# Splitting an encoder layer's second weights in four parts between the chunks of the layer's first step

## The diff under test

The split of W2 for layers 1 to 5 moves from between two layers into the first step of the layer, in four parts of 128x512: on ScalarE a part follows the rectified chunks 1, 2, 3 and 4, and on GpSimd a part follows `hid_low` of the same chunks. Layer 0's split stays where it was, also in four parts. The semaphores of the split count four per layer. The first two of a layer's six looped steps are written out, so that the first one can differ, and SyncE's loop over the layers is unrolled. SyncE still loads the weights of layer l once all parts of layer l - 1 are split.

```diff
+SPLITS = 4
...
             def six_steps(l):
-                with eng.Fori(0, 3) as p:
+
+                step(8 * l + 1, 32 * l + 4, 1, 2, l, l, 4 * l + 2, layer_begin=l > 0)
+                step(8 * l + 2, 32 * l + 8, 0, 3, l, l, 4 * l + 2)
+                with eng.Fori(1, 3) as p:
                     step(8 * l + 2 * p + 1, 32 * l + 8 * p + 4, 1, 2 * p + 2, l, l, 4 * l + p + 2)
                     step(8 * l + 2 * p + 2, 32 * l + 8 * p + 8, 0, 2 * p + 3, l, l, 4 * l + p + 2)
...
                 step(8 * l + 8, 32 * l + 32, 0, 1, l + 1, l, 4 * l + 5, layer_end=True)
-                split(8 * l + 8, 32 * l + 32, l + 1)
...
-            with sp.Fori(1, LAYERS) as l:
+            for l in range(1, LAYERS):
...
-                sp.wait_ge(w2_hi_ready, l)
-                sp.wait_ge(w2_lo_ready, l)
+                sp.wait_ge(w2_hi_ready, SPLITS * l)
+                sp.wait_ge(w2_lo_ready, SPLITS * l)
                 weights(l)
...
-            def split_w2(l):
-
-                pool.wait_ge(w2_hi_ready, l + 1)
-                pool.tensor_tensor(w2_lo[:, :, :], w2_raw[:, :, :], w2_hi[:, :, :].bitcast(F32),
+            def split_w2(l, part):
+                pool.wait_ge(w2_hi_ready, SPLITS * l + part + 1)
+                sl = slice(KF // SPLITS * part, KF // SPLITS * (part + 1))
+                pool.tensor_tensor(w2_lo[:, sl, :], w2_raw[:, sl, :], w2_hi[:, sl, :].bitcast(F32),
                                    ALU.subtract).then_inc(w2_lo_ready, 1)
...
                 for f in range(KF):
                     hid_low(t, f)
+                    if layer_begin and f - 1 in range(SPLITS):
+                        split_w2(lf, f - 1)
...
-            schedule(pool, start, step, lambda u, t, l: split_w2(l))
+            schedule(pool, start, step)
...
-            def split_w2(l):
+            def split_w2(l, part):
+
                 act.wait_ge(w2_in, 16 * l + 16)
-                act.activation(w2_hi[:, :, :], w2_raw[:, :, :], ACT.Copy).then_inc(w2_hi_ready, 1)
+                sl = slice(KF // SPLITS * part, KF // SPLITS * (part + 1))
+                act.activation(w2_hi[:, sl, :], w2_raw[:, sl, :], ACT.Copy).then_inc(w2_hi_ready, 1)
...
                 for f in range(KF):
                     if ffn:
                         relu(t, f, lf)
+                    if layer_begin and f - 1 in range(SPLITS):
+                        split_w2(lf, f - 1)
...
-            def split(u, t, l):
-                act.wait_ge(ff_ps, t)
-                split_w2(l)
-
-            schedule(act, start, step, split)
+            schedule(act, start, step)
...
             def down(t, i, lf):
                 if i == 0:
                     pe.wait_ge(hid_lo_ready, 2 * t)
-                    pe.wait_ge(w2_lo_ready, lf + 1)
+                    pe.wait_ge(w2_lo_ready, SPLITS * (lf + 1))
```

More of the change, by code:

```diff
@@ L158, in encoder, with schedule @@
         w2_hi_ready, w2_lo_ready = sem("w2_hi_ready"), sem("w2_lo_ready")
-        def schedule(eng, start, step, split):
+        def schedule(eng, start, step):
             start()
@@ L268, in _ @@
             sp.wait_ge(w1_lo_ready, 2 * LAYERS)
-            sp.wait_ge(w2_hi_ready, LAYERS)
-            sp.wait_ge(w2_lo_ready, LAYERS)
+            sp.wait_ge(w2_hi_ready, SPLITS * LAYERS)
+            sp.wait_ge(w2_lo_ready, SPLITS * LAYERS)
             for dst, name in zip(both.attn_raw, ("wq", "wk", "wv")):
@@ L355, in first_step, with step @@
                 gather(7, (3,))
-                split_w2(0)
-            def step(u, t, par, b, la, lf, n, attn=True, ffn=True, prep=True, layer_end=False):
+                for part in range(SPLITS):
+                    split_w2(0, part)
+            def step(u, t, par, b, la, lf, n, attn=True, ffn=True, prep=True, layer_begin=False, layer_end=False):
                 if not ffn:
@@ L716, in step @@
                         add_positions(later)
-            schedule(dve, start, step, lambda u, t, l: None)
+            schedule(dve, start, step)
         @block.tensor
@@ L887, in start @@
                     less_max(-1, -4, c)
-            schedule(pe, start, step, lambda u, t, l: None)
+            schedule(pe, start, step)
 HEADS, HD, HALF = 16, 16, 32
```

## The computation

```python
for l in range(L):                                   # L = 6, D = 256, DF = 1024
    scores = jnp.einsum('btd,bsd->bts', h, h) * scale
    probs = jax.nn.softmax(scores, axis=-1)
    mha = jnp.einsum('bts,bsd->btd', probs, h)
    h1 = layernorm(h + mha, ln1_g[l], ln1_b[l])
    ff = jnp.maximum(h1 @ W1[l] + b1[l], 0.0) @ W2[l] + b2[l]
    h = layernorm(h1 + ff, ln2_g[l], ln2_b[l])
```

## Where the time went without the edit

| | |
|---|---|
| median of 3 runs | 2752.86 us (2751.93 to 2754.24) |
| the profiled execution, its own time | 2755.41 us |
| span of its trace | 2753.5 us |
| TensorE matmul, busy | 2446.4 us (89%) |
| VectorE, busy | 2127.2 us (77%) |
| GpSimd, busy | 1498.5 us (54%) |
| ScalarE, busy | 1375.2 us (50%) |

### Profiler output for the unedited kernel

The page is one execution under the profiler, slowest core; times in us unless marked ns, Lnnn a source line. Parts: engine busy times, 40 slices in busy tenths (PEclk is TensorE's granted clock), DMA queues, the critical chain, the costliest instruction groups (busy, mean ns, idle before and its releaser), DMA issues. The chain is left out here.

```text
span 2753.5 us, 62005 instructions
## 1 busy us (share of the span) xinstructions
PE 2446.4 (89%) x21988; PEld 2236.8 (81%) x21988; DVE 2127.2 (77%) x5308; ACT 1375.2 (50%) x2649; POOL 1498.5 (54%) x1401
## 2 busy tenths in 40 slices
PE   3999999999999999999999999858777776389997
PEld 3899989998999899988999899847666665389897
DVE  5777787778777877788778877657888887556878
ACT  2555555555555555555555455346545444155542
POOL 7555565556555655565556655553232266272545
PEclk7999999999999999999999999979998888699999
DMA  5210011101110101011100002021001022496854
GB/s 127 68 43 33 12 53 46 46 20 53 46 46 19 53 35 38 28 25 63 46 31 20 22 15 73 16 79 59 25 25 41 25 70 95 163 314 199 250 175 159
DMA packets 130625, 189.59 MB, mean 69 GB/s; under 512 B 13424, under 2 KB 105072, under 8 KB 130416
## 3 DMA queue, kind: packets, MB, share of 16 engines
q1 hardware_dynamic: 116592, 149.00, 16.2%
q0 software_dynamic: 13824, 37.77, 4.6%
HBM read 86.05 MB, written 74.97 MB: 58 GB/s over the span
## 5 line engine op out<-in xcount | busy, mean ns | idle before, releaser
L318 POOL TENSOR_TENSOR hid_lo<-hid,hid_hi 128x512 fp32r<-128x512 f32 x384 | 511.7, 1345 | 51.5 <-ACT hid_hi L413 50.7
L408 ACT ACTIVATE hid<-ps_hid,b 128x512 f32<-128x512 f32 x384 | 264.6, 689 | 424.7 <-PE ps_hid L36 345.1
L34 PE MATMUL ps_hid<-w_hi,hid_lo 128*128 128x256 f32 x1536 | 449.0, 292 | 3.6 <-POOL hid_lo L318 3.6
L35 PE MATMUL ps_hid<-w_lo,hid_hi 128*128 128x256 f32 x1536 | 436.3, 284 | 0.0
L36 PE MATMUL ps_hid<-w_hi,hid_hi 128*128 128x256 f32 x1536 | 435.7, 284 | 0.0
L340 POOL TENSOR_TENSOR rs<-ve,minus_half 128x1 f32<-128x1 f32 x192 | 130.8, 681 | 510.9 <-DVE ve L611 510.4
L34 PE MATMUL ps_hid<-h1T_hi,w_lo 128*128 128x512 f32 x768 | 307.1, 400 | 10.4 <-ACT hid L408 8.4
L34 PEld LDWEIGHTS ps_hid<-w_hi,hid_lo 128*128 128x128 f32 x1536 | 295.8, 193 | 15.2 <-issue 11.2
L35 PE MATMUL ps_hid<-h1T_lo,w_hi 128*128 128x512 f32 x768 | 302.7, 394 | 0.0
L36 PE MATMUL ps_hid<-h1T_hi,w_hi 128*128 128x512 f32 x768 | 301.5, 393 | 0.0
L35 PEld LDWEIGHTS ps_hid<-w_lo,hid_hi 128*128 128x128 f32 x1536 | 296.1, 193 | 0.0
(11 more groups left out here) (280 smaller groups left out, 7198.6 us busy)
## 6 DMA issues: line engine op xcount, KB each, us to landing
hraw<-state SPq DMA_DIRECT2D x48, 512.0 KB, 3.0
sorted_x<-zeros SPq DMA_DIRECT2D x20, 1024.0 KB, 5.5
f_xb<-sorted_x SPq DMA_DIRECT2D x80, 256.0 KB, 4.0
sorted_z<-f_zb SPq DMA_DIRECT2D x80, 256.0 KB, 3.0
w_raw<-in_w SPq DMA_DIRECT2D x12, 1024.0 KB, 9.9
w_raw<-in_moe SPq DMA_DIRECT2D x48, 128.0 KB, 2.3
y_dram<-a_y SPq DMA_DIRECT2D x8, 512.0 KB, 2.9
w_raw<-y_dram SPq DMA_DIRECT2D x8, 512.0 KB, 5.6
```

The costliest lines, as they stand in the source:

```text
L34: pe.matmul(out, a[1], b[0], start=first, stop=False)
L35: pe.matmul(out, a[0], b[1], start=False, stop=False)
L318: pool.tensor_tensor(hid_lo[:, f, :], hid[f % 2][:, :], hid_hi[:, f, :].bitcast(F32), ALU.subtract).then_inc(hid_lo_ready, 1)
L408: act.activation(hid[f % 2][:, :], ps_hid[f % 2][:, :], ACT.Relu, bias=b1[:, f:f + 1]).then_inc(hid_ready, 1)
```

## Expected

TensorE was taken to set the encoder's pace, except in layers' first steps. Rectifier wait 8.4 us plus 2 us of the h wait, less 0.5 us for instructions: about 10 us off 2752.9, so 2743 us, range 2735 to 2752.

## On the chip

The kernel needs nearly the same time, 0.27% more.

The changed kernel takes 2765.93 us in the median (2760.25 to 2768.82, 13 runs) and the kernel before, measured beside it, 2760.03 us (2751.93 to 2764.25, 13 runs): a ratio of 1.0027, 95% interval 1.0015 to 1.0038. It is slower: the medians lie 5.9 us apart, and by the ratio it is some 7 us. The profiled execution took 2764.38 us, its span 2762.5 us.

A forecast was written before the change was run, and what follows sets the result against it.

The forecast's parts named there:

- The rectifier's wait, 8.4 us in five steps: TensorE's wait for the rectifier in five layers' first steps, at most 1.7 us each; predicted to go nearly whole.
- The wait for h: TensorE's six waits for normalized h, 13.1 us, some 9 us in the five first steps; 2 us predicted to go.
- The 4.60 us: GpSimd's whole second-weight remainder ahead of the first hid_lo; predicted as four pieces of some 1.2 us, first hid_lo at once.
- VectorE's h operation is stretched more often: In the first steps, h operation of 1.41 us beside a running GpSimd stretched more often; a reason the h wait goes only partly.
- ScalarE's four short copies: ScalarE's added copies in the first steps, predicted to fall in gaps where it waits for TensorE anyway.
- 0.5 us for more instructions: Cost subtracted from the predicted 10.4 us gain for the added instructions.
- The weight loads, some 8 us later: Next layer's weight loads start later and could hold up the load of h behind them; h predicted to have slack.
- The way to the other side: Pieces fill GpSimd, small VectorE operations wait, h 4 us later than forecast in five steps: 2763 us; slower given 0.08.

## Review

### Why the prediction was wrong

The prediction was 2743 us, 10 us faster than the 2752.9 us of the kernel before; the changed kernel took 2765.93 us, against 2760.03 us for the kernel before beside it: 0.27% slower (interval 0.15% to 0.38%), some 7 us.

The cause of the measured outcome is this. Before, TensorE lost 1.7 us to the rectifier in the middle of a layer's first step and 1.8 us at its end, waiting for the normalized h, the input of its last transposes. The change took the first wait away, but h was ready at the same time as before: the transposes of h start 24.04 us behind the step's first rectified chunk before, and 23.99 us after. TensorE only arrived earlier and waited 3.65 us in one piece. That is a draw. The loss is the clock: in or right behind the single long wait the granted clock went from 1.00 to 0.50 in all five layers (before: in one of five), and the matmuls of the next 3 to 6 us ran at about half rate. With unused matmuls put into the wait, h was as late as before, the clock stayed at 1.00, and the five first steps together fell from 206.2 to 198.5 us, 7.7 us, against 200.6 us in the kernel before (which holds one clock fall of 1.4 us). The whole kernel took 2757.9 us with them, against 2765.9 us without.

Why h was no earlier can be read from VectorE, which makes it. In a first step it works almost without a gap up to the last h. Beside a running GpSimd operation, its operations with two inputs in SBUF take 1.4 to 1.6 us instead of 0.48 us. Before, GpSimd's single piece of 4.60 us stretched one of them to 4.75 us, and others were stretched beside the chunks: 8.5 us in all. With four parts it was 8.4 us in all. Without this loss, the same work of VectorE took 12.2 to 12.3 us in the two kernels and in all five variants tried, so the loss is what moves h. With the parts cut to one column it was 5.6 us and h came 2.8 us earlier; with the parts one chunk earlier it was 7.3 us and h came 1.1 us earlier. This is a sum read from seven traces; no run took the contention away by itself.

Point by point:

- **The rectifier's wait, 8.4 us in five steps, goes whole.** Right: no such wait is left. This was a true reading of a wait, but not of time. A wait that goes is worth something only if the next one doesn't take it over.
- **The wait for h gets 2 us shorter.** This is the step that failed. It grew from 1.8 to 3.65 us in each first step, 9.1 us in five. The prediction compared GpSimd's load after the change with a middle step, found the last rsqrt 3 us late by that, and then still credited 2 us against the kernel before. It should have laid the same distance on the kernel before: there the last rsqrt already came 21.75 us behind the first `relu`, against 16.45 us in a middle step (454.12 less 437.67 us), so 5.3 us late and not 3, and the estimate for the changed kernel had to be held against that. It comes at 21.70 us. With h bound to VectorE and GpSimd and not to TensorE, freeing TensorE upstream lengthens its wait by just as much. The prediction also took GpSimd's gaps in a middle step as small, from the one of 0.46 us. The same step has one of 1.83 us, and what ends it is VectorE:

```profile
442.77 0.55 POOL L336 TENSOR_TENSOR rs<-ve,minus_half 128x1 f32<-128x1 f32 x1 [1.83 <-DVE ve L557]
...
454.12 0.72 POOL L336 TENSOR_TENSOR rs<-ve,minus_half 128x1 f32<-128x1 f32 x1 [0.26 <-DVE ve L557]
```

- **The 4.60 us become four pieces of some 1.2 us, and the first chunk no longer stands behind them.** The second half is right, the first missed. In layer 5 the parts took 1.29 to 1.48 us each, 5.5 us together. The whole piece had partly filled a time in which GpSimd has nothing else to do; with the parts behind chunks 1 to 4, GpSimd idles 1.83 us ahead of the first rsqrt and is then busy without a break until 0.4 us ahead of the last one. With the parts one chunk earlier, one of them in that gap, the kernel took 2754.4 us, 0.12% below the kernel before (interval 0.02% to 0.21%). With the parts cut to one column it took 2744.7 us. To let the rsqrt pass a part brought the third tile 1.1 us forward and the last one 0.14 us; the wait stayed at 3.5 us and the kernel took 2767.3 us.
- **VectorE's h operation is stretched more often beside a busy GpSimd.** The stretching is real: in the first steps of both kernels `h` takes 1.40 to 1.44 us beside a running GpSimd operation and 0.48 us otherwise. But the prediction counted it only as something that the change adds; the loss of the kernel before, 8.5 us with the 4.75 us operation in it, could be summed up from its trace and was as large. The Trainium skill, "SBUF — State Buffer", section "Who interferes with whom", says that a VectorE instruction with two SBUF inputs contends with a GpSimd instruction that reads SBUF. The traces agree: the operations with x, g and be from SBUF are stretched, while `x<-ps_m,rinv,hraw`, which has one input in PSUM, keeps its 0.48 us beside a running GpSimd operation.
- **ScalarE's four short copies are free.** Nearly: they were all there in the run with the narrow parts, which had the shortest first steps, 36.8 us. That is 1.6 us more than a middle step; 0.8 us of it is the wait for h, and whether the copies have a share in the rest is not shown.
- **0.5 us for more instructions.** Right in size: with the split at its old place in the changed code, the second step of each layer took 0.13 us longer and the kernel 2757.6 us, 0.08% below before; the interval of its ratio (0.9982 to 1.0001) includes no change at all.
- **The weight loads, some 8 us later, don't hold up h's load.** Right: no wait of TensorE for that load shows in layers 1 to 5.
- **The way to the other side, 2763 us, by h coming 4 us later than forecast.** The side came true, and that the time lay near 2763 us is luck: this way put the kernel 10 us above 2752.9 us, and it came 5.9 us above 2760.03 us. Its reason held in part. The small operations were held up, but by no more than before, and h came no later than before. The clock, which the prediction put at nothing, made the loss.

The clock was readable before the change: layer 3 of the kernel before had the same two waits of 1.7 and 1.8 us as the others, and took 41.28 us instead of 39.84 us. Busy times there (window, length, busy of PE, PEld, DVE, ACT and POOL, then the granted clock, DMA share and GB/s):

```profile
962.00:963.00 1.00, 1.00 (x9) 1.00 (x9) 0.82 (x2) 0.39 (x1) 1.00 (x1) 0.75 0.00 0
963.00:964.00 1.00, 1.00 (x6) 1.00 (x5) 1.00 (x3) 0.00 (x0) 1.00 (x2) 0.50 0.00 0
```

The clock fell to 0.50 when TensorE was already working again (from 961.09 us on). A look at why one of five like steps was 1.4 us longer would have shown that the clock can fall at this place, and that lengthening the wait there was dangerous.

What stays open: by the ratio the loss is 1 to 2 us more than the 5.9 us that the traces show in the encoder, which is within the spread of the unchanged last part. In how many steps the clock falls is known from one traced execution of each kernel; that of the kernel before took 2755.41 us, 4.6 us less than its median, and its 13 runs spread over 12 us. It was also not tried whether h can be made ready earlier by giving a part of the W2 remainder to another engine.

### What to carry to other kernels

Before a wait of the pacing engine is counted as gain, find the next wait behind it and ask who sets its end: if the end hangs on another engine's queue (here VectorE's work and GpSimd's last rsqrt, 21.7 us behind the step's start in both kernels), the time moves there and is not saved. GpSimd work costs VectorE what it stretches, in one piece or in four: sum that up before and after the change, and put the work beside VectorE operations that it does not stretch. Two short waits of TensorE can be cheaper than one of their sum, since the long one took the clock down with it five times of five, and the two short ones once in five.

### What the runs showed of the hardware

TensorE's granted clock fell from 1.00 to 0.50, from the 2.4 GHz level to the 1.2 GHz level, in or behind every idle time of 3.6 to 3.7 us in the five first steps of the changed kernel, and of 3.5 us with the rsqrt ahead of the part, and matmuls of 256 columns then started every 0.21 us instead of every 0.12 us. It was given back after 3 to 6 us of work, at a cost of 1.0 to 2.5 us each time, against the 39.7 us of the same step with the idle time filled. With an idle time of 2.5 to 2.6 us in the same place two steps of five took the 1.2 us longer, and with two idle times of 1.7 and 1.8 us one of five in the kernel before, by 1.4 us. The Trainium skill, "TensorE: Matmul & The Clock Gate", section "What's actually happening", gives 1.2 GHz as the clock of an idle TensorE. The traces agree for the long wait: the clock was at 0.50 in or behind it in all five first steps. Behind the shorter ones it stayed at 1.00 more often than not, in three steps of five with 2.5 to 2.6 us.

28 matmuls that nobody reads, put into the idle time, kept the clock at 1.00 and took 8.1 us off the changed kernel's median.

VectorE's `scalar_tensor_tensor` of 128x256 in float32 took 0.48 us alone and 1.4 to 1.6 us beside a GpSimd operation of 1.3 us; beside the one of 4.60 us it took 4.75 us.
